# A transformer block on one core: division and weight loads moved into attention, x1 scaled by ScalarE, lists beside the shared expert, totals added by accumulating loads

### What does this kernel compute?

```python
# attention
q, k, v = heads of x @ wq, x @ wk, x @ wv      # q and k are turned by rope
weights = softmax(q @ k.T / sqrt(16))
x1 = layernorm(x + (weights @ v) @ wo)
# experts
scores = sqrt(softplus(x1 @ gate_w.T))
_, idx = top_k(scores + gate_b, 2)
cw = scores at idx, zero elsewhere
y = sum over e of (cw[:, e] * silu(x1 @ w1[e].T) * (x1 @ w3[e].T)) @ w2[e].T
z = (silu(x1 @ sw1.T) * (x1 @ sw3.T)) @ sw2.T
out = layernorm(x1 + y + z)
```

### What does the change do?

- In attention GpSimd, in each body, loads the sums of the body before (8 heads of one batch), VectorE inverts them, and GpSimd stores the inverses, loads the results chunk by chunk, multiplies and stores them. The last body's results are divided in mixing, by GpSimd, for the last quarter of the rows of chunks 4 to 7.
- w1 and w3 are loaded in attention, after the lists are cleared and before the second body's staging of values, and waited for there.
- x1 is scaled by ScalarE (Identity with scale and bias), with the bias made by VectorE.
- The lists that are left when mixing ends are written beside the shared expert, and GpSimd loads the finished list and gathers the first four tiles there.
- In the finish the totals are added to x1 by an accumulating DMA on GpSimd's queue, with a ring of four tiles, instead of a load and an addition on GpSimd. The last chunk is stored tile by tile.

```diff
+def sums_of(d, m, T):
+
+    b, gp = m // (NKV // 2), m % (NKV // 2)
+    n = 2 * REP * T // P
+    rows = d["sums"][bass.ds(gp * 2 * REP, 2 * REP), bass.ds(b * T, T)]
+    return rows.rearrange("h (a t) -> h a t", t=n)
...
+    SUM_AT, INVERT_AT, STORE_AT, DIVIDE_AT = 2, 4, 5, 6
...
+                    if not first:
+                        normalize(n - 1, r)
+
+            def normalize(m, r):
+
+                b, gp = m // (NKV // 2), m % (NKV // 2)
+                body_sums = sums_of(d, m, T)
+                if r == SUM_AT:
+                    for i in range(2):
+                        pool.wait_ge(out_stored[i], (m + 1) * (U // 2) * NSTORE * 16)
+                        pool.nop(nofuse=True)
+                    pool.dma_start(sums[:, :], body_sums).then_inc(sums_loaded, 16)
+                if r == STORE_AT:
+                    pool.wait_ge(sums_inverted, m + 1)
+                    pool.nop(nofuse=True)
+                    pool.dma_start(body_sums, sums[:, :]).then_inc(inverses_stored, 16)
+                    pool.wait_ge(inverses_stored, (m + 1) * 16)
+                    pool.nop(nofuse=True)
+                if r == DIVIDE_AT:
+                    for c in range(NCH):
+                        q = m * NCH + c
+                        tokens = bass.ds((b * NCH + c) * CH, CH)
+                        rows = d["attnT"][bass.ds(gp * P, P), tokens]
+                        pool.dma_start(raw[:, :], rows).then_inc(raw_loaded, 16)
+                        src = d["sums"][bass.ds(gp * 2 * REP, 2 * REP), tokens].unsqueeze(1).broadcast_to([2 * REP, HD, CH])
+                        pool.dma_start(inv[:, :], src).then_inc(raw_loaded, 16)
+                        pool.wait_ge(raw_loaded, (q + 1) * 32)
+                        nc.gpsimd.tensor_tensor(raw[:, :], raw[:, :], inv[:, :], ALU.mult).then_inc(divided, 1)
+                        pool.wait_ge(divided, q + 1)
+                        pool.nop(nofuse=True)
+                        pool.dma_start(rows, raw[:, :]).then_inc(quotients_stored, 16)
+                        pool.wait_ge(quotients_stored, (q + 1) * 16)
+                        pool.nop(nofuse=True)
...
             clear_lists(nc, pool, d, B * NS, zero, vacant, filled, cleared)
+            for which, (name, shared) in enumerate((("w1T", "sw1T"), ("w3T", "sw3T"))):
+                pool.dma_start(w13[:, which, :, 0:E * INTER], d[name]).then_inc(w13_loaded, 16)
+                pool.dma_start(w13[:, which, :, E * INTER:WIDTH], d[shared]).then_inc(w13_loaded, 16)
+            pool.wait_ge(w13_loaded, 64)
             if BODIES > 1:
...
+                    if r == INVERT_AT and not first:
+                        dve.wait_ge(sums_loaded, n * 16)
+                        nc.vector.reciprocal(sums[:, :], sums[:, :]).then_inc(sums_inverted, 1)
...
-            sp.dma_start(sums[:, :], flat_sums).then_inc(sums_loaded, 16)
-            sp.wait_ge(sums_inverted, 1)
-            sp.dma_start(flat_sums, sums[:, :]).then_inc(inverses_stored, 16)
-            sp.wait_ge(inverses_stored, 16)
-
-            def load_raw(chunk, i):
+            def load_attn(chunk, i):
                 tokens = slice(chunk * CH, (chunk + 1) * CH)
                 sp.dma_start(attnT[i][:, :, :], d["attnT"].rearrange("(k p) t -> p k t", p=P)[:, :, tokens])\
-                    .then_inc(raw_loaded[i], 16)
-                for k in range(KC):
-                    src = d["sums"][k * NKV:(k + 1) * NKV, tokens].unsqueeze(1).broadcast_to([NKV, HD, CH])
-                    sp.dma_start(inv[i][:, k, :], src).then_inc(raw_loaded[i], 16)
+                    .then_inc(attn_loaded[i], 16)
+                if chunk >= RAW_FROM:
+                    if chunk == RAW_FROM:
+                        sp.wait_ge(inverses_stored, 16)
+                    src = d["sums"][(KC - 1) * NKV:KC * NKV, tokens].unsqueeze(1).broadcast_to([NKV, HD, CH])
+                    sp.dma_start(inv[i][:, :], src).then_inc(inv_loaded[i], 16)
...
+                if t == 2:
+                    sp.dma_start(sums[:, :], body_sums).then_inc(sums_loaded, 16)
+                if t == SUB + 2:
+                    sp.wait_ge(sums_inverted, 1)
+                    sp.dma_start(body_sums, sums[:, :]).then_inc(inverses_stored, 16)
...
-                    act.wait_ge(var_ready, front + 1)
-                    nc.scalar.activation(std[front % 2][:, :], meanvar[front % 2][:, 1:2], ACT.Sqrt,
+                    u = front
+                    act.wait_ge(var_ready, u + 1)
+                    nc.scalar.activation(std[u % 2][:, :], meanvar[u % 2][:, 1:2], ACT.Sqrt,
                                          bias=eps[:, :]).then_inc(std_ready, 1)
+                    act.wait_ge(shift_ready, u + 1)
+                    if u >= R:
+                        act.wait_ge(x1_turned, u - R + 1)
+                        act.wait_ge(x1_stored[u % R], u // R * 16)
+                    nc.scalar.activation(x1[u % R][:, :], res[u % 2][:, :], ACT.Identity, scale=rstd[u % 2][:, 0:1],
+                                         bias=shift[u % 2][:, 0:1]).then_inc(x1_ready, 1)
...
-            def divide(chunk):
-                i = chunk % 2
-                dve.wait_ge(raw_loaded[i], (chunk // 2 + 1) * NRAW * 16)
-                nc.vector.tensor_tensor(attnT[i][:, :, :], attnT[i][:, :, :], inv[i][:, :, :], ALU.mult)\
-                    .then_inc(attn_ready, 1)
-
-            divide(0)
-                if front is not None and front % SUB == 1 and front // SUB + 1 < NT // SUB:
-                    divide(front // SUB + 1)
+                if front == SUB:
+                    dve.wait_ge(sums_loaded, 16)
+                    nc.vector.reciprocal(sums[:, :], sums[:, :]).then_inc(sums_inverted, 1)
+                    if u >= 2:
+                        dve.wait_ge(x1_ready, u - 1)
-                    if u >= R:
-                        dve.wait_ge(x1_turned, u - R + 1)
-                        dve.wait_ge(x1_stored[u % R], u // R * 16)
-                    nc.vector.tensor_scalar(x1[u % R][:, :], res[u % 2][:, :], meanvar[u % 2][:, 0:1],
-                                            rstd[u % 2][:, 0:1], ALU.subtract, ALU.mult).then_inc(x1_ready, 1)
+                    nc.vector.scalar_tensor_tensor(out=shift[u % 2][:, :], in0=meanvar[u % 2][:, 0:1], scalar=-1.0,
+                                                   in1=rstd[u % 2][:, :], op0=ALU.mult, op1=ALU.mult).then_inc(shift_ready, 1)
...
-            pool.wait_ge(attn_ready, 1)
-            for which, (name, shared) in enumerate((("w1T", "sw1T"), ("w3T", "sw3T"))):
-                pool.dma_start(w13[:, which, :, 0:E * INTER], d[name]).then_inc(w13_loaded, 16)
-                pool.dma_start(w13[:, which, :, E * INTER:WIDTH], d[shared]).then_inc(w13_loaded, 16)
+            def divide(chunk):
+                i, q = chunk % 2, chunk - RAW_FROM
+                pool.wait_ge(attn_loaded[i], (chunk // 2 + 1) * 16)
+                pool.wait_ge(inv_loaded[i], (q // 2 + 1) * 16)
+                nc.gpsimd.tensor_tensor(attnT[i][:, KC - 1, :], attnT[i][:, KC - 1, :], inv[i][:, :], ALU.mult)\
+                    .then_inc(last_divided, 1)
...
+                if s == 1 and RAW_FROM <= chunk + 1 < NT // SUB:
+                    divide(chunk + 1)
 
                 while done < len(lists) and done < t - 14:
                     g, u = lists[done]
                     route_lists(nc, pool, rt, d, g, (u,))
                     done += 1
-            for g, u in lists[done:]:
-                route_lists(nc, pool, rt, d, g, (u,))
-            pool.wait_ge(w13_loaded, 64)
...
+def gather(nc, pool, d, keep, k, r):
+
+    H = SLOTS // P
+    picks, entry, x, copied, gathered = keep["picks"], keep["entry"], keep["gather_x"], keep["entry_copied"], keep["gathered"]
+    col = pool.value_load(picks["col"][0:1, bass.ds(k, 1)], min_val=0, max_val=keep["n_cols"] - H)
+    nc.gpsimd.tensor_copy(entry[r][:, :, :].rearrange("p h a -> p (h a)"),
+                          picks["list"][:, bass.ds(col, H), :].rearrange("p h a -> p (h a)")).then_inc(copied, 1)
+    pool.wait_ge(copied, k + 1)
+    pool.nop(nofuse=True)
+    for h in range(H):
+        at = bass.IndirectOffsetOnAxis(ap=entry[r][:, h, 0:1], axis=0)
+        pool.indirect_dma_start(out=x[r % GATHERS][:, h, :], out_offset=None, in_=d["x1"], in_offset=at)\
+            .then_inc(gathered[r % GATHERS], 16)
...
-            sp.wait_ge(rt["listed_sem"], TOPK * NT * 16)
-            sp.dma_start(picks["list"][:, :, :].rearrange("p h a -> p (h a)"),
-                         d["slot_token"].rearrange("(p h) a -> p (h a)", p=P).bitcast(U32)).then_inc(list_loaded, 16)
             for j in range(2):
                 sp.wait_ge(sh.y_read, (j + 1) * SUB)
-                sp.dma_start(rows(d["total"], sh.order[j]), sh.res[j][:, :, :]).then_inc(base_stored, 16)
-                sp.dma_start(sh.x1[j][:, :, :], rows(d["x1"], sh.order[j + 2])).then_inc(sh.x1_loaded[j], 16)
-            sp.wait_ge(list_loaded, 16)
```

(89 more changed lines are left out.)

64 lines of the change are left out of this document (34 added, 30 removed).

### What did one profiled run look like?

How to read it: one execution, slowest core, us unless ns; L and a number is a source line. 1 busy time by engine, 2 the same in 40 slices (tenths; PEclk the granted TensorE clock), 3 DMA queues, 4 the chain that set the end, 5 groups by cost and what they waited for, 6 DMA issues and landing times. The chain is left out here.

```text
span 3815.0 us, 87439 instructions
## 1 busy us (share of the span) xinstructions
PE 3517.3 (92%) x29416; PEld 1595.4 (42%) x29417; DVE 3142.3 (82%) x3376; ACT 2556.4 (67%) x4817; POOL 510.0 (13%) x554
## 2 busy tenths in 40 slices
PE   8949999999999999999999999999999485699978
PEld 5613333333333333333333333333333243488854
DVE  4558999999999999999999999998999366344447
ACT  2207888888888888888888888887888022244432
POOL 3310023000000000000000000000000026366631
PEclk9958999999999999999999999998999697899989
DMA  4521013100100010010101001000100663366655
GB/s 133 154 56 21 18 42 129 27 21 14 23 18 22 14 27 21 14 23 17 22 14 27 22 14 27 13 22 14 27 22 14 205 208 100 126 119 115 119 133 188
DMA packets 115418, 223.57 MB, mean 59 GB/s; under 512 B 26304, under 2 KB 29568, under 8 KB 111808
## 3 DMA queue, kind: packets, MB, share of 16 engines
q1 hardware_dynamic: 79776, 133.28, 12.8%
q0 software_dynamic: 25504, 61.46, 7.6%
q10 hardware_dynamic: 9696, 23.07, 1.6%
HBM read 130.34 MB, written 86.31 MB: 57 GB/s over the span
## 5 line engine op out<-in xcount | busy, mean ns | idle before, releaser
L597 DVE TENSOR_REDUCE blockmax<-ps_m 128x2 f32<-128x1024 f32 x2088 | 2550.1, 1226 | 151.3 <-PE ps_m L482 129.3
L582 ACT ACTIVATE probs<-ps_s 128x512 f32<-128x512 f32 x4096 | 2225.0, 596 | 472.7 <-PE ps_s L514 411.3
L482 PE MATMUL ps_m<-kT,qT 48*128 48x512 f32 x4176 | 1538.7, 461 | 52.1 <-DMA qT<-scratch_q_parts 33.7
L514 PE MATMUL ps_s<-qT,kT 50*128 50x512 f32 x4096 | 1541.8, 452 | 44.0 <-ACT probs L582 23.7
L528 PE MATMUL ps_o<-probs,vs 128*32 128x256 f32 x16384 | 1312.4, 395 | 0.0
L514 PEld LDWEIGHTS ps_s<-qT,kT 50*128 50x128 f32 x4096 | 630.4, 187 | 901.3 <-ACT probs L582 840.3
L482 PEld LDWEIGHTS ps_m<-kT,qT 48*128 48x128 f32 x4176 | 619.1, 189 | 91.7 <-DVE blockmax L597 56.5
L528 PEld LDWEIGHTS ps_o<-probs,vs 128*32 128x32 f32 x16384 | 331.5, 108 | 748.8 <-issue 375.7
L413 POOL COPY vs<-v_all 128x256 f32 (+1 forms) x64 | 25.6, 401 | 2552.2 <-PE ps_o L528 2541.1
L959 PE MATMUL ps_w<-wo,attnT 128*128 128x512 f32 x256 | 134.1, 674 | 70.9 <-DVE res L1027 37.3
L1489 DVE TENSOR_TENSOR moe_hid<-ps_mu,moe_gated 128x256 f32<-128x256 f32 (+1 forms) x120 | 50.3, 420 | 141.7 <-PE ps_mu L1379 141.7
(11 more groups left out here) (188 smaller groups left out, 2291.4 us busy)
## 6 DMA issues: line engine op xcount, KB each, us to landing
qT<-scratch_q_parts SPq DMA_DIRECT2D x396, 64.0 KB, 2.1
scratch_q_parts<-stage SPq DMA_DIRECT2D x32, 512.0 KB, 6.2
kT<-scratch_k_parts SPq DMA_DIRECT2D x102, 128.0 KB, 4.2
scratch_total<-zero POOLq DMA_DIRECT2D x34, 256.0 KB, 6.8
xt<-in_xT SPq DMA_DIRECT2D x8, 1024.0 KB, 5.3
scratch_attnT<-result SPq DMA_DIRECT2D x256, 32.0 KB
attnT<-scratch_attnT SPq DMA_DIRECT2D x8, 1024.0 KB
inv<-scratch_sums SPq DMA_DIRECT2D x32, 256.0 KB
```

Source lines behind the costliest of these rows:

```text
L482: last = nc.tensor.matmul(ps[:, side, :], qT[r][rows, u * P:(u + 1) * P], kT[kr][rows, kb * CH:(kb + 1) * CH], start=True, stop=True)
L514: nc.tensor.matmul(ps_s[q % RING][:, :], kT[r // NCH % 2][rows, s * P:(s + 1) * P], qT[r % NQ][rows, x // 2 * CH:(x // 2 + 1) * CH], start ...
L582: nc.scalar.activation(probs[s % NR][:, j * CH:(j + 1) * CH], ps_s[q % RING][:, :], ACT.Exp).then_inc(probs_ready, 1)
L597: nc.vector.reduce_max(blockmax[rr % 2][:, :, u, kb], ps[:, :, :], AX.X).then_inc(max_scores_read, 1)
```

### How long did it take before?

| what | value |
|---|---|
| time, median of 3 runs | 3822.59 us (3803.19 to 3826.92) |
| profiled execution: its time, its span | 3816.79 us, 3815.0 us |
| TensorE matmul busy | 3517.3 us (92%) |
| VectorE busy | 3142.3 us (82%) |
| ScalarE busy | 2556.4 us (67%) |
| GpSimd busy | 510.0 us (13%) |
| mean granted TensorE clock | 0.951 |
| HBM read, written | 130.34 MB, 86.31 MB |

### What was expected?

Attention was taken as bound by TensorE up to 2950 us, then a chain of stages where TensorE often waits. Gains of 109 us less costs of 25 us gave net 84: 3822.6 - 84 = 3739 us, range 3700 to 3775.

### What happened to the run time?

Run time went down by 1.3%.

| what | before | after |
|---|---|---|
| time, median | 3821.72 us (3803.19 to 3826.92, 4 runs) | 3764.24 us (3758.84 to 3777.92, 4 runs) |
| profiled span | 3815.0 us | 3763.3 us |
| mean granted TensorE clock | 0.951 | 0.955 |
| TensorE, VectorE, ScalarE, GpSimd busy | 3517.3, 3142.3, 2556.4, 510.0 us | 3524.9, 3098.8, 2580.6, 587.1 us |
| HBM read, written | 130.34, 86.31 MB | 137.68, 93.65 MB |

The ratio is 0.9872, with a 95% interval of 0.9843 to 0.99: the change makes the kernel 1.3% faster, by 57.5 us between the medians. The prediction was 3739 us, 84 us faster, with a range of 3700 to 3775.

What follows compares the result with a forecast made beforehand.

Steps and rivals of the forecast that it cites:

- Start of mixing: Ahead of mixing's first tile: TensorE's wait of 33.6 us falls to some 13, saving 20 us.
- Late chunks: In mixing: TensorE loses 37.3 us to late divided chunks; loads leave or shrink to a quarter, saving about 32 us.
- the clock behind them: In mixing: TensorE no longer returns at the low clock, 1.2 GHz, after each stall, saving about 12 us.
- leftover lists: Ahead of the shared expert: GpSimd's lists behind the 30.8 us wait go beside it, saving 29 us.
- Ahead of the routed experts: GpSimd, after some 38 us of lists, gathers without awaiting the totals' stores: about 8 of 15.8 us go.
- The wait for the weights in attention: In attention: loading 6.5 MB stops TensorE about 20 us once, plus 2 at the low clock.
- The reading of the slack: In attention: GpSimd's clearing ends only 5.3 us before the next values are wanted, and the weights are awaited there.
- Inversions: In attention: VectorE's seven inversions cost about 3 us.
- the division itself hidden: In attention: the division should fit in the two items of time GpSimd has, some 80 us.
- The feared case: In attention: a body's division takes over 100 us, values come 20 us late in seven bodies, kernel near 3880 us.
- Finish: In the finish: the 8.8 us wait for VectorE goes; with the split last store, 8 us saved.

### Why was the prediction right, and where it fell short?

The change was forecast to win 109 us and cost 25, net 84; the medians moved by 57.5 us and the two profiled spans by 51.7. The direction and the range (3700 to 3775, measured 3764) hold, and so does the term for the start of mixing. The one for attention comes out near its size partly by luck. Those for the stretch ahead of the routed experts, for mixing's chunks and for the finish were too large. The main cause of the measured outcome is the division's move out of mixing: with the division put back alone the kernel took 3800.7 us, 36.4 more than the changed kernel, and in the traces the start of mixing and mixing itself took 37.1 us more. Term by term:

- **Start of mixing, 20 us less forecast.** Measured 19.7: the first product comes 14.3 us after attention and not 34.0. With the division back it was 34.2. Right in mechanism and size.
- **Late chunks and the clock behind them, 32 and 12; leftover lists, 29.** Forecast together 73 us less for mixing, measured 64.3. In that stretch TensorE stood idle 56.9 us less, where 61 were forecast, and was busy 7.4 us less (176.6 against 169.2), where 12 were forecast for the clock. The idle time is made of 28.2 for the lists (a wait of 30.8 us became 2.6), 18.9 instead of 32 for late chunks (37.3 became 18.4), and 9.8 that the forecast left out, for waits on VectorE's routing sums (18.2 became 8.4). By experiment the lists brought 26.5 us of the 64.3 (mixing grew by so much when they alone were put back) and the division 17.2. The forecast took for granted that no new wait would come for the quarter that is still divided in mixing. That step failed: GpSimd divides it behind the remainder of a late tile, TensorE waits 18.4 us at the first tiles of four chunks, and each time starts again at 1.2 GHz. With that division one tile earlier mixing took 183.3 us instead of 201.9. The forecast also put the 18.3 us of the second chunk down to the weights. With the division out of mixing, weights loaded there cost nothing (201.3 us of mixing against 201.9), so they were not a cause by themselves; with the division back but the weights elsewhere the long wait did not return either. It took both: before the change the inverses of that chunk landed 29 us after their issue, at 3016.5 us, together with the last of the weights, and without the weights 11 us after it.
- **Ahead of the routed experts, 8 us less forecast, 10.9 more measured.** This is the step of the prediction that missed most, by 19 of the 32 us between the forecast and the two spans. It took the lists as saved in full ahead of the shared expert (29) and then another 8 us from gathering early. But the early shared chunks keep TensorE busy for less than 40 us, and GpSimd's chain beside them, 30 indirect stores of 1.26 us each, the list's load, four gathers and the block's end, fills the 63.6 us of the stretch. The forecast had added up 38 us of it and left out that the list must land and be loaded (7 us) and that the four gathers (13 us) end ahead of a block that all engines leave together. With the leftover lists put back in mixing alone the stretch fell from 63.6 to 48.0 us: 15.6 of the 26.5 us that they had cost before were handed on to the next wait, and 10.9 won.
- **The wait for the weights in attention, 20 us and 2 for the clock.** Measured 18.4 us for the one item (59.1 us for 40.7), 13.9 of them as a wait and 4.5 at the low clock, so the wait was sized too long and the clock too short. The reading of the slack, 5.3 us between GpSimd's clearing and the next values, gave the wait before the run. With the load in mixing the item took 40.9 us again and the kernel 3743.1. With the load left there but awaited only at the end of attention the kernel took 3743.7 us, 20.6 less, and yet the item of its trace took 57.1 us, without a wait and at 1.2 GHz. So that this load in this place costs the 18 us is shown; that it does so by being awaited is argued from the times alone.
- **Inversions, 3 us; the division itself hidden.** An item in which VectorE inverts takes 41.2 us where others take 40.9, in nearly all of seven bodies, some 2 us. The four divisions of a body ran from 853 to 897 us in the first of them, 44 us, inside the 80 that GpSimd has. The feared case, over 100 us, was far off. In all, attention's end moved by 26.7 us where 25 were forecast, but the terms above measured 20.4 together. Another 3.7 are chance: an item that stayed at 1.2 GHz cost 9.1 us in the trace after (50.0 us for 40.9) and one 5.4 in the trace before (46.3). Where the last 2.6 went is open.
- **Finish, 8 us less forecast, 5.3 measured.** VectorE no longer runs beside GpSimd, whose six large additions went to the DMA engines. VectorE's scaling of the output and the remainder of its hidden tile before, and the two after:

```profile
L1650 DVE TENSOR_SCALAR fin_res<-fin_res,fin_meanvar,fin_rstd 128x512 f32<-128x512 f32 x32 | 28.0, 939 | 0.3
L1173 DVE TENSOR_TENSOR fin_low<-fin_hid,fin_high 128x512 fp32r<-128x512 f32 (+1 forms) x18 | 17.0, 944 | 0.9 <-ACT fin_high L1159 0.9
...
L1742 DVE TENSOR_SCALAR fin_res<-fin_res,fin_meanvar,fin_rstd 128x512 f32<-128x512 f32 x32 | 15.3, 542 | 0.3
...
L1235 DVE TENSOR_TENSOR fin_low<-fin_hid,fin_high 128x512 fp32r<-128x512 f32 (+1 forms) x18 | 12.2, 679 | 0.9 <-ACT fin_high L1221 0.9
```

The means before hide a few long ones: three of the 32 scalings took 4.8 us where the others took 0.54, and three of the 18 remainders 1.06 to 3.10 us where the others took 0.68, each of them beside one of the six additions and over shortly after it, as here:

```profile
3753.14 4.56 POOL L1580 TENSOR_TENSOR fin_total<-fin_total,shared_x1n 128x2048 f32<-128x2048 f32 x1 [15.00 <-DMA fin_total<-scratch_total]
...
3755.15 3.10 DVE L1173 TENSOR_TENSOR fin_low<-fin_hid,fin_high 128x512 fp32r<-128x512 f32 x1
```

The Trainium skill, GPSIMD Engine Reference, Specifications, says that GpSimd shares its SBUF interface with VectorE and that they contend when VectorE is in a mode that uses both ports or has two SBUF inputs. The trace agrees in that both operations were long beside an addition and at no other time. VectorE's addition that reads PSUM took 678 ns before and 682 after, but none ran beside an addition of GpSimd, so it tells nothing of the contention. The wait for the remainder fell from 8.8 us only to 4.7, so the term, 8 for a measured 5.3, was half too large.

Summed from the traces: +26.7 in attention, -19.7, -64.3, +10.9, 0 and -5.3 give the 51.7 us. Against the forecast 19 us were missing ahead of the routed experts, 9 in mixing, 3 in the finish and 2 in attention.

### What carries over to other kernels?

Work that is moved beside another stage wins only what that stage can cover: add up the whole chain of the engine that takes it, with landings, loads and the block's end, and compare it with the time of the engine that it runs beside. Where an engine gives a short new step to TensorE, look at what stands ahead of that step in its order: here 1.3 us of division, one tile too late, cost 18.6 us. And a load that is issued early need not be awaited early: the same 6.5 MB cost 18 us in the stage that awaited them ahead of its next values and nothing in a stage that had room for them.

### What did the runs show of the hardware?

TensorE's clock makes most of what differs between the traces in stretches that the experiments leave alone. After each of attention's body boundaries, where TensorE stops for about 3 us, it fell to 1.2 GHz. Mostly the next item was as long as others (40.9 us), but now and then the clock stayed low. In the kernel after this happened once in the later bodies, where no weight load was under way (stretch, length, busy PE, PEld, DVE, ACT, POOL with counts, granted clock, DMA share, GB/s):

```profile
1315.00:1325.00 10.00, 10.00 (x56) 3.62 (x54) 6.04 (x5) 5.86 (x11) 0.40 (x1) 0.50 0.20 55
1325.00:1335.00 10.00, 10.00 (x60) 3.00 (x56) 5.57 (x5) 5.40 (x10) 0.00 (x0) 0.50 0.01 2
```

and the item took 50.0 us, 9.1 more. The same happened twice in the kernel with the gathers moved and not at all, in the later bodies, in that with the lists moved back, though attention is the same in both. Over all eight traces it is 8 of the 50 body boundaries without the weight load, one of them in the kernel before (46.3 us). In all six traces that have the weight load at a body boundary the item there took 56.6 to 65.4 us, and only one of the six, with 57.1, awaits the load late, which leaves open whether the load's traffic has a part in keeping the clock low. The first item of attention shows the same: the clock stood at 0.50 in the window from 310 to 320 us in the kernel with the division in mixing and at 1.00 in the kernel after, TensorE being busy all the time in both, and the item's results left 9.5 us later. The Trainium skill, TensorE: Matmul & The Clock Gate, What's actually happening, says that the clock has two levels, 1.2 and 2.4 GHz; the windows agree, at 0.50 and 1.00 with mixtures only where a window spans a change.

GpSimd's two-input operations also stretch VectorE's smallest ones. In mixing the bias of x1, 128 x 1, took 0.16 us alone and 1.00 us beside GpSimd's subtraction of 1.15 us that makes the remainder of x1 (timeline of VectorE and GpSimd after):

```profile
3006.80 0.16 DVE L1109 SCALAR_TENSOR_TENSOR shift<-meanvar,rstd 128x1 f32<-128x1 f32 x1
...
3009.80 1.15 POOL L1134 TENSOR_TENSOR halves<-x1T,halves 128x512 f16<-128x512 f32 x1 [23.70 <-DVE halves L1103]
3009.96 1.00 DVE L1109 SCALAR_TENSOR_TENSOR shift<-meanvar,rstd 128x1 f32<-128x1 f32 x1
```

The bias ends within 0.02 us of the subtraction (3010.96 and 3010.95), and so it does in 29 of the 30 tiles in which the two overlap: the small operation lasts until GpSimd's is over. So beside GpSimd the bias keeps VectorE nearly as long as the scaling of the whole tile did before (1.27 us beside such a subtraction, 0.55 alone), and most of what moving the scaling to ScalarE was to free was not freed there.
